# GpSimd makes three taps of V's last turn, and scales Q after its block copies and lifts

### What is the reference?

```python
x = jnp.transpose(mixed, (0, 2, 1))
x = jnp.pad(x, ((0, 0), (0, 0), (KC - 1, 0)))
y = conv_general_dilated(x, conv_weight[:, None, :], (1,), 'VALID',
                             feature_group_count=conv_weight.shape[0])
y = jnp.transpose(jax.nn.silu(y), (0, 2, 1))
q, k, v = ...                                  # 16 heads of 128 channels each
out_i = (q_i * exp(gc_i)) @ S0 + attn @ v_new  # the scaling of Q is the product with exp(gc)
```

### What was edited?

VectorE leaves out turn 7 of V. GpSimd makes its three taps as three products over both heads (128 x 2 x 255, 254 and 253, into `shifted`) and three sums into `chan_v`. GpSimd's list after Q's last turn is put in a new order: the root of K, all block copies and lifts, the turn of V, and then the four scalings of Q. A new semaphore `pool_v` counts the six instructions; whoever waited for turn 7 on `taps_done` waits for it.

```diff
     "vector":
...
-        proj.V.4 proj.V.5 kq.2 YX.0.2 YX.0.3 proj.V.6 proj.V.7 ye.0 ye.1 kq.3 total kS.0 kS.1 ye.2
+        proj.V.4 proj.V.5 kq.2 YX.0.2 YX.0.3 proj.V.6 ye.0 ye.1 kq.3 total kS.0 kS.1 ye.2
...
     "gpsimd":
...
-        proj.Q.6 kroot.0 proj.Q.7 place.0 kp.0 lift.0 lift.1 kp.1 kp.2 kroot.1 place.1 kp.3
+        proj.Q.6 kroot.0 proj.Q.7 kroot.1 place.0 lift.0 lift.1 place.1 proj.V.7 kp.0 kp.1 kp.2 kp.3
...
         def convolved(engine, s, b):
 
-            if b in POOL_TURNS[s]:
+            if s == V and b in POOL_TURNS[V]:
+                engine.wait_ge(pool_v, N_POOL_V * (POOL_TURNS[V].index(b) + 1))
+            elif b in POOL_TURNS[s]:
                 engine.wait_ge(pool_taps, N_POOL_TAPS * (POOL_TURNS[s].index(b) + 1))
...
+            def convolve_v(b):
+
+                at, pair = N_POOL_V * POOL_TURNS[V].index(b), slice(2 * b, 2 * b + 2)
+                raw_pair = raw_v[b // 2][:, 2 * (b % 2):2 * (b % 2) + 2, :]
+                product = shifted[:].rearrange("p a h t -> p (a h t)").rearrange("p (h t) -> p h t", h=2)
+                pool.wait_ge(first_tap[V], FIRST_TAPS[V].index(b) + 1)
+                pool.wait_ge(pool_taps, N_POOL_TAPS * len(POOL_TURNS[Q]))
+                for back in range(1, TAPS):
+                    acc, made = chan_v[:, pair, back:], product[:, :, 0:T - back]
+                    if at + back > 1:
+                        pool.wait_ge(pool_v, at + 2 * back - 2)
+                    pool.tensor_tensor(made, raw_pair[:, :, 0:T - back],
+                                       w_conv[:, V, pair, TAPS - 1 - back:TAPS - back].broadcast_to([P, 2, T - back]),
+                                       ALU.mult).then_inc(pool_v, 1)
+                    pool.wait_ge(pool_v, at + 2 * back - 1)
+                    pool.tensor_tensor(acc, acc, made, ALU.add).then_inc(pool_v, 1)
```

More of the change, by code:

```diff
@@ L57 @@
         yo.3 o.2 fac.2 o.3 fac.3 oT.2 oT.3""",
[L58 to L61, removed]
-        proj.V.4 proj.V.5 kq.2 YX.0.2 YX.0.3 proj.V.6 proj.V.7 ye.0 ye.1 kq.3 total kS.0 kS.1 ye.2
[L63 to L69, removed]
+    "vector": """xnT gate_ins gates gc proj.K.0 proj.K.1 proj.K.2 proj.K.3 proj.K.4 proj.K.5 proj.K.6 proj.K.7 knorm.0 gram.0.0 gram.0.1 knorm.1 gram.1.0 gram.1.1 knorm.2 gram.2.0 gram.2.1 knorm.3 gram.3.0 gram.3.1 pack.3.1 pack.3.3 blocks sub.0.31 flip.1 flip.0 proj.V.0 proj.V.1 proj.V.2 YX.0.0 kq.0 kq.1 YX.0.1 proj.V.3 proj.V.4 proj.V.5 kq.2 YX.0.2 YX.0.3 proj.V.6 ye.0 ye.1 kq.3 total kS.0 kS.1 ye.2 below.0 digits.0 fac.0 ye.3 fac.1 o.0 o.1 kS.2 kS.3 below.1 digits.1 fac.2 o.2 fac.3 o.3 below.2 digits.2""",
+    "gpsimd": """clear fours rows.0 rows.1 rows.2 rows.3 preset masks.0 masks.1 masks.2 masks.3 consts proj.Q.0 proj.Q.1 pack.0.0 pack.0.1 pack.0.2 pack.0.3 pack.1.0 pack.1.1 pack.1.2 pack.1.3 pack.2.0 pack.2.1 pack.2.2 pack.2.3 pack.3.2 proj.Q.2 proj.Q.3 proj.Q.4 proj.Q.5 proj.Q.6 kroot.0 proj.Q.7 kroot.1 place.0 lift.0 lift.1 place.1 proj.V.7 kp.0 kp.1 kp.2 kp.3""",
     "sync": """
@@ L148 @@
 FIRST_TAPS[K] = turns_in(ACT_STEPS, "proj")[K]
-N_TAPS, N_POOL_TAPS = 6, 7
+N_TAPS, N_POOL_TAPS, N_POOL_V = 6, 7, 6
 def silus(s, g):
@@ L283, in sandwich @@
         taps_done = {s: sem(f"taps_done_{name}") for s, name in ((K, "k"), (V, "v"), (Q, "q"))}
-        pool_taps = sem("pool_taps")
+        pool_taps, pool_v = sem("pool_taps"), sem("pool_v")
         silu_done = {K: sem("silu_k"), V: sem("silu_v"), Q: sem("silu_q")}
@@ L498, in settle @@
                     pool.wait_ge(lifted[before[1]], 2)
+                    return
+                if before[:2] == ("proj", V):
+                    pool.wait_ge(pool_v, N_POOL_V * (POOL_TURNS[V].index(before[2]) + 1))
                     return
@@ L535, in _ @@
                         pool.memset(X[P // 2 * side:P // 2 * side + BLK, :, :, BLK:], 0.0).then_inc(y_preset, 1)
+                elif name == "proj" and step[1] == V:
+                    convolve_v(step[2])
                 elif name == "proj":
```

### What did one profiled run look like?

One profiled execution on the slowest core, in us unless ns is written; L12 is line 12 of the kernel. 1 busy time (PEld: TensorE's weight loads), 2 busy tenths in 40 slices (PEclk: granted clock), 3 DMA queues, 4 the chain that ended last, 5 costly groups with the idle time before them and its releaser, 6 DMA issues.

```text
span 149.0 us, 3325 instructions; the slowest of 8 cores (147.5 to 149.0 us)
## 1 busy us (share of the span) xinstructions
PE 134.9 (91%) x1084; PEld 118.8 (80%) x1084; DVE 121.4 (82%) x365; ACT 115.3 (77%) x347; POOL 75.1 (50%) x124
## 2 busy tenths in 40 slices
PE   7899999798999999999559999779999999999990
PEld 7878786597998888843159999579999999888980
DVE  0637998899699999999999579999469698497663
ACT  3134799999996569999999999999788955721981
POOL 7743999459988999999970490840011000000000
PEclk9999999999999999999985699968999999999999
DMA  3792762733103755451008980000044000000000
GB/s 113 166 310 84 225 204 24 265 138 67 74 4 141 165 177 170 129 156 56 0 0 284 235 328 7 0 4 0 2 133 154 1 0 4 0 0 0 4 0 35
DMA packets 3888, 14.38 MB, mean 97 GB/s; under 512 B 416, under 2 KB 928, under 8 KB 3488
## 3 DMA queue, kind: packets, MB, share of 16 engines
q1 hardware_dynamic: 3872, 14.17, 31.3%
HBM read 14.04 MB, written 0.13 MB: 95 GB/s over the span
## 4 chain that ended last, share of the span: by engine, by line
PE 47%; ACT 36%; DVE 9%; issue 4%; DMA 2%; DVEq 0%; ACTq 0%
PE work L636 9%; PE proj L602 8%; PE pair L636 8%; DVE chan_k L361 5%; PE proj L820 5%; ACT chan_v L907 4%; PE proj L636 4%; ACT L1046 3%; PE work L654 3%; ACT ffn_low L1111 2%; DMA x_sb<-in_x 2%; ACT chan_k L907 2%; ACT raw_v L919 2%; ACT L1048 2%; ACT Lneg L1002 2%
## 5 line engine op out<-in xcount | busy, mean ns | idle before, releaser
L602 PE MATMUL proj<-yo,w_raw 128*128 128x256 f32 (+1 forms) x192 | 37.8, 348 | 1.5 <-DVE chan_k L361 1.4
L602 PEld LDWEIGHTS proj<-yo,w_raw 128*128 128x128 f32 x192 | 31.4, 190 | 6.0 <-DVE chan_k L361 2.4
L361 DVE SCALAR_TENSOR_TENSOR chan_v<-raw_v,small,chan_v 128x255 f32<-128x255 f32 (+2 forms) x48 | 23.0, 551 | 0.1
L361 DVE SCALAR_TENSOR_TENSOR chan_k<-proj,small,chan_k 128x255 f32<-128x255 f32 (+2 forms) x48 | 19.0, 474 | 1.2 <-ACT chan_k L907 1.1
L479 POOL TENSOR_TENSOR chan_q<-chan_q,eg 128x512 f32<-128x512 f32 x4 | 7.5, 1876 | 23.5 <-PE pair L654 12.5
L456 POOL TENSOR_TENSOR chan_q<-chan_q,shifted 128x256 f32<-128x256 f32 x24 | 17.6, 733 | 1.9
L451 POOL TENSOR_TENSOR shifted<-raw_q,small 128x256 f32<-128x256 f32 x24 | 14.9, 622 | 0.0
L1172 DVE TENSOR_TENSOR pair<-prod,pair 128x110 f32<-128x110 f32 (+30 forms) x56 | 12.2, 260 | 0.2
L1167 DVE TENSOR_TENSOR prod<-lb,pair 128x110 f32<-128x110 f32 (+30 forms) x56 | 12.0, 251 | 0.3
L907 ACT ACTIVATE chan_k<-proj,small 128x256 f32<-128x256 f32 x16 | 6.6, 472 | 3.6 <-PE proj L602 3.6
L602 PE MATMUL proj<-w_raw,yo 128*128 128x512 f32 x16 | 7.6, 605 | 1.3 <-ACT zs L1057 1.1
(11 more groups left out here) (297 smaller groups left out, 381.7 us busy)
## 6 DMA issues: line engine op xcount, KB each, us to landing
w_raw<-in_w_pieces SPq DMA_DIRECT2D x16, 512.0 KB, 4.3
ffn_raw<-in_w_ffn SPq DMA_DIRECT2D x3, 1024.0 KB, 11.2
w_o<-in_w_out SPq DMA_DIRECT2D x4, 512.0 KB, 4.8
x_sb<-in_x SPq DMA_DIRECT2D x1, 256.0 KB, 3.5
small<-in_small SPq DMA_DIRECT2D x1, 144.5 KB, 3.2
out<-x_sb SPq DMA_DIRECT2D x1, 128.0 KB, 1.7
```

The costliest lines, as they stand in the source:

```text
L361: engine.scalar_tensor_tensor(out=acc, in0=src, scalar=w_conv[:, s, h, TAPS - 1 - back:TAPS - back], in1=acc, op0=ALU.mult, op1=ALU.add).t ...
L602: ins = pe.matmul(ps, a, b, start=(i == 0), stop=(i == len(terms) - 1))
```

### How fast was the old version?

| what | value |
|---|---|
| time, median of 3 runs (lowest to highest) | 150.72 us (150.44 to 150.99) |
| time of the profiled execution | 150.7 us |
| span of its slowest core | 149.0 us |
| TensorE busy | 134.9 us, 91% |
| VectorE busy | 121.4 us, 82% |
| ScalarE busy | 115.3 us, 77% |
| GpSimd busy | 75.1 us, 50% |
| taps of V on VectorE (48 instructions) | 23.0 us, mean 551 ns |
| scaling of Q on GpSimd (4 instructions) | 7.5 us, mean 1876 ns |
| lifts on GpSimd (4 copies of 32x512) | 2.4 us, mean 605 ns |
| copies into `M` on GpSimd (2 of 32x1024) | 2.1 us, mean 1068 ns |

### What was predicted before the run?

The prediction took TensorE from join MY.1.2 on to set the end, after VectorE's transposes; 150.7 us plus 1.0 for stalls plus 0.3 for late silus minus 0 for relief gave 152.0 us, with 150.0 to 154.0 for 8 times in 10.

### Did it help?

Slower: a run takes 3.7% more time than it did.

The changed kernel took 155.94 us (median of five runs, 155.73 to 157.39) against 150.72 us before (five runs, 150.44 to 150.99): 1.037 times as long, with a 95% interval of 1.034 to 1.039. It is 5.2 us slower.

A forecast was written before the change was run, and what follows sets the result against it.

The forecast's parts named there:

- TensorE set the end from its join MY.1.2 on: TensorE from 97.6 us: starts join MY.1.2 at 97.62, then nearly continuously busy up to the last layer norm.
- taking turn 7 off VectorE is worth nothing: VectorE after 97.94: six taps fewer, 2.7 us, behind the transposes MY.1.2 needs; worth about nothing at the end.
- a collision between GpSimd's instructions and VectorE's taps: GpSimd work beside VectorE's taps: the second scaling of Q had cost VectorE 1.0 us, the third was held itself.
- two stalls instead of one, +1.0 us: VectorE's 18 taps before MY.1.2's transposes: meet three to five GpSimd instructions, half win, one stall more, +1.0 us.
- late silus about +0.3: ScalarE's chain, turns 0 to 2: copies and lifts moved to about 78 to 82 make silus late, about +0.3 us.
- the copies and the turn of V at 78 to 91 us: GpSimd's list: copies and lifts about 78 to 82, beside turns 0 to 2; turn of V about 82 to 91.
- If half of these win: Of about three to five GpSimd instructions met by the 18 taps before the transposes, half hold a tap.
- The strongest way for the other side: VectorE keeps winning, GpSimd works in its gaps, turn 7 comes before ScalarE asks at 108.4: 150.4 us.
- The old stall ahead of the transposes: VectorE's taps before MY.1.2's transposes: the 1.0 us stall goes, of which ScalarE's copy, ready at 97.0, leaves 0.3.

### Why was the prediction wrong?

**The cause.** The kernel got 5.2 us slower because GpSimd's three products and three sums of V's turn 7, with the block copies and lifts moved ahead of them, run beside VectorE's taps, and there each GpSimd instruction that reads SBUF holds up a tap. On core 4, 18 taps of turns 0 to 2 took 15.74 us instead of 9.39. All that stands behind them in VectorE's list was late. The first of it was the product kq.0 (`attnT<-work`): TensorE stood idle 3.15 to 4.62 us (by core) for the accumulator bank that it empties, and on the one core read for it (core 5) the granted clock was 0.50 for some 5 us afterwards. Six such instructions put in the same place with a result that nobody uses gave 155.75 us, against 152.82 without them; fourteen fills in their place, which read nothing, gave 150.22 (they also put off two scalings of Q).

**What held.** The prediction had TensorE set the end from its join MY.1.2 on, and it did: the loss at that join, 5.4 us in the median of the cores, is the loss of the span, 5.3. The step that taking turn 7 off VectorE is worth nothing held as well: with the collision present in both, the kernel whose VectorE still makes the turn took 155.75 us and the one whose VectorE doesn't 155.94, and in the latter nothing waited for GpSimd's result. The mechanism was the right one: a collision between GpSimd's instructions and VectorE's taps, with about 1 us lost per instruction as wide as a scaling that wins (two scalings cost 2.07 us). How often it would strike, where, and what would wait for it was not.

**The step that failed** was the term "two stalls instead of one, +1.0 us", with its neighbour "late silus about +0.3": together 1.3 us, where the kernel lost 5.2. It was wrong in three ways.

- *Which taps.* The sum counted stalls in turns 3 to 5, ahead of the transposes that MY.1.2 needs. Those turns took 7.72 us instead of 8.20; most of GpSimd's list was over by then. The stalls fell on turns 0 to 2 and cost VectorE 6.35 us there, where the sum had 0.3 us for late silus and nothing else. The prediction itself had put the copies and the turn of V at 78 to 91 us, and the copies alone take turns 0 to 2, which ended at 82.65 us before, into the turn of V: the slower the taps, the longer they stay beside GpSimd.
- *Which wait.* The sum looked at the transposes that MY.1.2 needs. But behind turns 0 to 2 stands kq.0 first, and TensorE's join LM.0.2 writes the bank that kq.0 reads. Before, kq.0 ended at 84.66 and LM.0.2 started at 87.33 on core 4, so there was slack of 2.7 us and no idle time to point at it. Nothing in the sum stood for that wait. With kq.0 ahead of turn 2's taps in VectorE's list and all else as changed, the time fell from 155.94 to 154.29 us, and the wait at LM.0.2 was gone; in its place TensorE waited on core 4 2.22 us at the join MY.1.1 and 1.74 us at MY.1.2, both for transposes that were late for the same cause. So the wait that the sum left out is worth 1.6 us when taken away alone. For the 3.5 us that remain (154.29 against 150.76) the trace points to the transposes, which the sum did look at, but without carrying the delay of turns 0 to 2 over to them.
- *Who wins.* "If half of these win" was too kind. From 82 to 88.5 us all six taps met a GpSimd instruction and took 1.24 to 1.50 us. The profile before had one scaling that held a tap and one that was held itself, 3.55 us, which had suggested an even match.

**What was left out** is the clock. Median over the cores, TensorE was 4.3 us late at LM.0.2 and 5.4 us late at MY.1.2; in between the granted clock on core 5 was 1.00 before, and 0.50, then 0.75 after. The 1.1 us more fit that, but no run isolates them.

**The strongest way for the other side**, that VectorE keeps winning and GpSimd works in its gaps, did not come: the six instructions took 1.09 to 1.34 us each, hardly held. The old stall ahead of the transposes shrank (turns 3 to 5 took 7.72 us instead of 8.20), and it did not count, since the delay was made before.

**How it adds up.** Copies, scalings and the six instructions follow one line of arithmetic, an estimate from the traces of core 4: beside running GpSimd instructions VectorE gets one tap through for each, so each costs its own length less the 0.4 us that a free tap takes. By that the four lifts and the second copy (4.2 us from the first start to the last end) cost 2.2 us, measured 2.1; two scalings (1.34 and 1.40 us) cost 1.9, measured 2.07; and the six instructions, from 82.17 to the end of the taps at 88.53, some 4 us, measured 4.24 (15.74 less 11.50). In kernel times, the new order with turn 7 left on VectorE cost 2.1 us (152.82 against 150.76); the six instructions in it 2.9 more (155.75); giving up VectorE's own taps the last 0.2 (155.94, from other runs), which is no more than the spread of the runs. Of the order's 2.1 us, the copies and lifts alone are not the larger part: with them early but the scalings put off by the fills, turns 0 to 2 took 11.50 us and the kernel 150.22 us, so that much delay fits almost wholly into the slack (the kernel also gained a little later on, where turns 3 to 5 met no stall and took 7.18 us). It is the two scalings behind them, 2.07 us more on the taps, that took the delay past the slack. And the turn of V is not dear only because of its place: behind the old order of GpSimd's list, beside turn 6, six taps lasted 7.22 instead of 2.4 us, some 0.6 of that beside a block copy, and the kernel took 152.71 us.

The Trainium skill, "SBUF — State Buffer", section "Who interferes with whom", says that a VectorE instruction with two SBUF inputs contends with a GpSimd instruction that reads SBUF, and not with one that only writes it. The runs agree: 1252 ns per tap beside products and sums, 473 beside fills. The Trainium skill, "SBUF — State Buffer", section "Summary: rules for kernel authors", has the one that issues second fully blocked until the first finishes. The lengths are of that size (a tap of 471 ns at 1.24 to 1.50 us beside instructions of 1.09 to 1.34), though which one is held differed between stretches.

### What carries over to other kernels?

Moving work from VectorE to an idle GpSimd is no relief while VectorE works on two SBUF operands: here six GpSimd instructions spared it 2.4 us and took about 4.2 from it even in the mildest of the two places tried (six taps of turn 6 took 7.22 instead of 2.4 us, with some 0.6 of that beside a block copy). Place such GpSimd work beside VectorE work with an operand in an accumulator bank (products of that kind kept their 0.69 us beside GpSimd's lifts), and price it, while VectorE has two-operand instructions to run, by the length of each GpSimd instruction that reads SBUF, less one VectorE instruction. And when a stretch of an engine's list is made longer, look at everything that stands behind it in order, above all at reads that only free a bank: their slack does not show as a wait in the profile before. Taking one such wait away gives back only the distance to the next: here 1.6 of 5.2 us.

### What did the runs show of the hardware that was not expected?

- GpSimd's fills and VectorE's taps do not touch each other: 14 fills in 8.07 us (on core 4), and the taps beside them at 472 to 486 ns.
- VectorE's products kq and its transposes are not touched either. In the profile before, kq.1 took 0.69 us and the two transposes behind it 0.62 beside GpSimd's lifts, and as much in the changed kernel where scalings ran; kq.3, with no GpSimd work beside it, also took 0.69. The products kq read an accumulator bank, the transposes have one operand.
- For who is held no rule came out. In the changed kernel, where GpSimd's instructions follow one another within 0.1 us, it took its own time and every tap waited. In the kernel with the fills, where the first scaling came to taps already running, that scaling took 5003 ns and ten taps beside it 474 to 477 ns each. But one scaling in the kernel with the new order alone also came to running taps (82.97 us, after 0.47 us idle) and got through in 1.34 us. This stays open.
- The kernel with the new order and the fills took 0.4% less than the kernel before (0.993 to 0.999 times): work that does nothing, but keeps two scalings of Q off VectorE's taps of turns 0 to 5. No run separates that from the rest of the new order.
- The block copies and lifts, on 32 partitions, hold taps too: beside the lifts four taps of the changed kernel took 821 to 824 ns each, where a lift took about 0.73.
